# Top-16 attention stage: values and row sums from two sets of products in one layout, normalised on VectorE

**Profiler page.** How to read it: one execution, slowest core, us unless ns; L and a number is a source line. 1 busy time by engine, 2 the same in 40 slices (tenths; PEclk the granted TensorE clock), 3 DMA queues, 4 the chain that set the end, 5 groups by cost and what they waited for, 6 DMA issues and landing times. The chain is left out here.

```text
span 12898.9 us, 221391 instructions
## 1 busy us (share of the span) xinstructions
PE 9440.9 (73%) x62287; PEld 7052.5 (55%) x62287; DVE 7584.8 (59%) x19547; ACT 5808.5 (45%) x14503; POOL 5351.6 (41%) x6317
## 2 busy tenths in 40 slices
PE   6666666666666688888888788888878888872673
PEld 3455555555555466666666555555555555672442
DVE  8788888888888433333333577777753333337613
ACT  1454545454545344444444455555543333441521
POOL 3444444444444211111111688888851111110273
PEclk9788888888888788888988999999986666785687
DMA  2000000000000000000000000000000000010133
GB/s 82 3 3 3 3 3 3 3 3 3 3 3 3 9 8 8 8 8 8 8 8 8 2 0 0 0 0 0 0 1 0 0 0 0 27 49 0 24 55 95
DMA packets 122609, 142.67 MB, mean 11 GB/s; under 512 B 17063, under 2 KB 107687, under 8 KB 122407
## 3 DMA queue, kind: packets, MB, share of 16 engines
q1 hardware_dynamic: 89687, 106.23, 2.7%
q0 software_dynamic: 30976, 24.53, 1.4%
q10 hardware_dynamic: 1872, 11.08, 0.2%
HBM read 84.42 MB, written 57.36 MB: 11 GB/s over the span
## 5 line engine op out<-in xcount | busy, mean ns | idle before, releaser
L671 DVE TENSOR_TENSOR_SCAN mam_dB<-mam_dA,mam_dB 128x1360 f32<-128x1360 f32 x512 | 1623.3, 3190 | 29.6 <-DVE mam_dB L660 29.3
L520 PE MATMUL mam_py<-mam_dA,ident 128*128 128x338 f32 x4096 | 1267.6, 454 | 0.0
L590 ACT ACTIVATE mam_dA<-mam_delta,mam_A 128x338 f32<-128x338 f32 x2048 | 1010.4, 569 | 542.0 <-PE mam_py L520 540.8
L437 POOL TENSOR_TENSOR mam_dA<-mam_dB,mam_brow 128x1014 f32<-128x1014 f32 x256 | 552.7, 2159 | 1341.9 <-DVE mam_dB L671 1306.6
L520 PEld LDWEIGHTS mam_py<-mam_dA,ident 128*128 128x128 f32 x4096 | 737.8, 190 | 323.4 <-issue 30.0
L476 PE MATMUL mam_pa<-mam_u_,mam_wdt 128*128 128x169 f32 x1024 | 335.5, 508 | 704.9 <-DVE mam_u_ L628 704.9
L1735 ACT ACTIVATE top_ex<-top_psc,top_nm 128x169 f32<-128x169 f32 (+1 forms) x1408 | 494.8, 398 | 665.6 <-POOL top_nm L1610 665.5
L1617 POOL TENSOR_SCALAR top_left<-top_left 128x338 f32<-128x338 f32 (+1 forms) x768 | 763.8, 995 | 61.4 <-DVE top_left L1824 1.4
L583 ACT ACTIVATE mam_brow<-mam_pb 128x507 f32<-128x507 f32 x512 | 298.9, 584 | 1085.1 <-PE mam_pb L491 1085.1
L1812 DVE MAX8 top_m<-top_psc 128x8 f32<-128x169 f32 (+1 forms) x1408 | 413.0, 331 | 619.2 <-POOL top_ex L1624 603.6
L1651 PE MATMUL top_psc<-top_kk,top_qb 128*128 128x169 f32 (+1 forms) x2816 | 595.8, 332 | 151.4 <-ACT top_ex L1735 149.9
(11 more groups left out here) (487 smaller groups left out, 25792.1 us busy)
## 6 DMA issues: line engine op xcount, KB each, us to landing
tok_xo<-in_xoff SPq DMA_DIRECT2D x64, 196.0 KB, 2.4
moe_table<-gt_rows SPq DMA_DIRECT2D x13, 936.0 KB, 3.7
tok_xb<-in_xbase SPq DMA_DIRECT2D x64, 169.0 KB, 2.3
mamba_out<-mam_mo SPq DMA_DIRECT2D x128, 84.5 KB, 1.8
att_ma<-mamba_out SPq DMA_DIRECT2D x128, 84.5 KB, 1.9
att_mb<-mamba_out SPq DMA_DIRECT2D x128, 84.5 KB, 1.9
moe_acc<-gt_accs SPq DMA_DIRECT2D x13, 832.0 KB, 3.7
ln_x<-moe_acc SPq DMA_DIRECT2D x13, 832.0 KB, 6.4
```

Of the source, the lines that this page charges most:

```text
L437: nc.gpsimd.tensor_tensor(dA[:, :, n0:n0 + n, 1:LT], dB[:, :, n0:n0 + n, 1:LT], across(brow[:, u, 0:n, :], 1, HALF), ALU.mult).then_inc(ai ...
L520: last = nc.tensor.matmul(py[:, 0:HALF, :], c.ident[:, :], dA[:, :, n_, 1:LT], start=(n_ == 0), stop=(n_ == S - 1))
L590: nc.scalar.activation(dA[:, :, n, 1:LT], delta[:, s], ACT.Exp, scale=A[:, n:n + 1]).then_inc(das["da"], 1)
L671: last = nc.vector.tensor_tensor_scan(flat(dB), flat(dA), flat(dB), 0.0, ALU.mult, ALU.add)
```

**Starting point.**

- time, median of 3 runs: 12928.18 us (12914.89 to 12934.74)
- profiled execution: 12900.66 us, span 12898.9 us
- whole kernel, busy: PE 9440.9, DVE 7584.8, ACT 5808.5, POOL 5351.6 us
- copy of `po` to `au` (L1784), 128 times: first start 7222.5 us, last start 9541.4 us
- top-16 stage, 7200 to 9560 us, busy: POOL 2095.22, PE 1897.25, DVE 1665.25, ACT 1289.70 us
- DMA queues, whole kernel: 2.7%, 1.4%, 0.2% of 16 engines' span

**Computes.**

```python
x = x + conv3(x)                         # depthwise, along the tokens
q, k, v = split(x @ qkv_w.T + qkv_b)     # per head [169, 16]
logits = einsum('bmd,bpd->bmp', q * scale, k)
_, idx = top_k(logits, 16)
k_sel, v_sel = gather(k, idx), gather(v, idx)
attn = softmax(einsum('bmd,bmkd->bmk', q * scale, k_sel), axis=-1)
out = einsum('bmk,bmkd->bmd', attn, v_sel)
return concat_heads(out) @ wo_w.T + wo_b
```

**Modification.** Values and sums no longer share the columns of one product. `vlo` and `vhi` now hold 16 columns of values and 16 of zeros, with the odd heads shifted by 16 columns, so that even and odd heads of a pair accumulate into the 32 partitions that belong to the pair. A second set of products with the constant `ones` in place of the values gives the row sums in the same layout, in the other half of `po`. Copy, permutation and the swapped weights `wox` go; Ln and Exp work on one half of `po`; the product moves from GpSimd to VectorE, which reads `po` directly; the projection is one product instead of two. A block with eight loads of `wox` goes from the set-up.

```diff
-        vlo, vhi = sb("vlo", [P, 2, NH * 32]), sb("vhi", [P, 2, NH * 32])
+        vlo, vhi, ones = sb("vlo", [P, 2, 288]), sb("vhi", [P, 2, 288]), sb("ones", [P, 2, 32])
...
-            @block.sync
-            def _(sp):
-                for j in range(4):
-                    for x in range(2):
-                        h = 2 * j + x
-                        sp.dma_start(wox[32 * j:32 * j + 16, x, :], c.dram["wo2"][16 * h:16 * h + 16, :]).then_inc(pre["w"], 16)
-                        sp.wait_ge(pre["w"], 64 + 16 * h)
...
-                    nc.vector.tensor_copy(sel[:, :].rearrange("p (j x d) -> p j x d", x=2, d=16)[:, :, x, :], swap[:, :, 1, :])
+                    nc.vector.memset(ones[:, x, 16 * x:16 * x + 16], 1.0)
...
-                dve.wait_ge(pre["w"], 64 + 16 * 7)
-                nc.vector.tensor_reduce(wm2[:, :], wox[:, :, :], AX.X, ALU.add).then_inc(pre["mean"], 1)
+                nc.vector.tensor_reduce(wm2[:, :], wo[:, :], AX.X, ALU.add).then_inc(pre["mean"], 1)
...
         def finish (GpSimd)
-                    yield 8.3
-                    pool.wait_ge(r["rz"], m + 1)
-                    pool.wait_ge(r["xc"], m)
-                    nc.gpsimd.tensor_tensor(at[:, :, :], au[:, :, :], rz[:, :, :], ALU.mult).then_inc(r["at"], 1)
...
         def finish (TensorE)
-                    pe.wait_ge(r["lnz"], m)
-                    for x in range(2):
-                        for keys, v, n in ((lo, vlo, P), (hi, vhi, KHI)):
-                            for j in range(4):
-                                h = 2 * j + x
-                                last = nc.tensor.matmul(po[32 * j:32 * j + 32, x, 0:NT], v[0:n, s, 32 * h:32 * h + 32],
-                                                        keys[0:n, s, h * NT:(h + 1) * NT], start=(n == P), stop=(n == KHI))
+                    pe.wait_ge(r["at"], m)
+                    for z in range(2):
+                        for x in range(2):
+                            for keys, v, n in ((lo, vlo, P), (hi, vhi, KHI)):
+                                for j in range(4):
+                                    h = 2 * j + x
+                                    w = ones[0:n, x, :] if z else v[0:n, s, x * P + 32 * j:x * P + 32 * j + 32]
+                                    last = nc.tensor.matmul(po[32 * j:32 * j + 32, z, 0:NT], w, keys[0:n, s, h * NT:(h + 1) * NT],
+                                                            start=(x == 0 and n == P), stop=(x == 1 and n == KHI))
                     last.then_inc(r["pv"], 1)
-                    yield 7.2
-                    pe.wait_ge(r["au"], m + 1)
-                    nc.tensor.matmul(po[:, :, 0:NT], sel[:, :], au[:, :, :], start=True, stop=True).then_inc(r["zs"], 1)
                     yield 9.5
                     pe.wait_ge(r["at"], m + 1)
                     pe.wait_ge(r["hs"], m)
-                    for x in range(2):
-                        nc.tensor.matmul(fa[:, 0:NT], wox[:, x, :], at[:, x, :], start=(x == 0), stop=False)
+                    nc.tensor.matmul(fa[:, 0:NT], wo[:, :], at[:, :], start=True, stop=False)
...
         def finish (ScalarE)
-                    nc.scalar.activation(au[:, :, :], po[:, :, 0:NT], ACT.Copy).then_inc(r["au"], 1)
-                    yield 7.6
-                    act.wait_ge(r["zs"], m + 1)
-                    nc.scalar.activation(rz[:, :, :], po[:, :, 0:NT], ACT.Ln).then_inc(r["lnz"], 1)
+                    nc.scalar.activation(rz[:, :], po[:, 1, 0:NT], ACT.Ln).then_inc(r["lnz"], 1)
                     act.wait_ge(r["lnz"], m + 1)
-                    nc.scalar.activation(rz[:, :, :], rz[:, :, :], ACT.Exp, scale=-1.0).then_inc(r["rz"], 1)
+                    nc.scalar.activation(rz[:, :], rz[:, :], ACT.Exp, scale=-1.0).then_inc(r["rz"], 1)
...
         def finish (VectorE)
-                    yield 0
+                    yield 8.9
+                    dve.wait_ge(r["rz"], m + 1)
+                    dve.wait_ge(r["xc"], m)
+                    nc.vector.tensor_tensor(at[:, :], po[:, 0, 0:NT], rz[:, :], ALU.mult).then_inc(r["at"], 1)
```

More of the change, by code:

```diff
@@ L1495, in top_attention_stage @@
         ps = lambda n, s: ctx.enter_context(nc.psum_tensor("top_" + n, s, F32))
-        names = ["hp", "qk", "q", "k", "qb", "v", "vkept", "pv", "au", "zs", "lnz", "rz", "at", "xc", "sq", "var", "lnv", "rstd", "hs"]
+        names = ["hp", "qk", "q", "k", "qb", "v", "vkept", "pv", "lnz", "rz", "at", "xc", "sq", "var", "lnv", "rstd", "hs"]
         r = Round(nc, "top", names, 1)
@@ L1504, in top_attention_stage @@
         bq, bk, bv, bo, cbo = (small[:, k:k + 1] for k in range(5))
-        wm2 = small[:, 6:8]
+        wm2 = small[:, 6:7]
         cent = sb("cent", [P, P])
@@ L1514, in top_attention_stage @@
         lo, hi = sb("lo", [P, 2, ROWS]), sb("hi", [KHI, 2, ROWS])
-        au, rz, at = sb("au", [P, 2, NT]), sb("rz", [P, 2, NT]), sb("at", [P, 2, NT])
+        rz, at = sb("rz", [P, NT]), sb("at", [P, NT])
         sq, rs = sb("sq", [P, NT]), sb("rs", [P, NT])
-        wox, sel = sb("wox", [P, 2, P]), sb("sel", [P, P])
         pp, fa, po = ps("pp", [P, 512]), ps("fa", [P, 512]), ps("po", [P, 2, 256])
@@ L1533, in _ @@
                 nc.gpsimd.memset(hmask[:, :], 0.0)
-                nc.gpsimd.memset(vlo[:, :, :], 1.0)
-                nc.gpsimd.memset(vhi[:, :, :], 1.0)
-                nc.gpsimd.memset(wox[:, :, :], 0.0)
+                nc.gpsimd.memset(vlo[:, :, :], 0.0)
+                nc.gpsimd.memset(vhi[:, :, :], 0.0)
+                nc.gpsimd.memset(ones[:, :, :], 0.0)
                 nc.gpsimd.memset(hp[:, :], 0.0)
@@ L1542, in top_attention_stage @@
         with nc.Block() as block:
-            @block.sync
-            def _(sp):
-                for j in range(4):
-                    for x in range(2):
-                        h = 2 * j + x
-                        sp.dma_start(wox[32 * j:32 * j + 16, x, :], c.dram["wo2"][16 * h:16 * h + 16, :]).then_inc(pre["w"], 16)
-                        sp.wait_ge(pre["w"], 64 + 16 * h)
             @block.vector
             def _(dve):
-                swap = c.ident[:, :].rearrange("p (j x d) -> p j x d", x=2, d=16)
                 for x in range(2):
-                    nc.vector.tensor_copy(sel[:, :].rearrange("p (j x d) -> p j x d", x=2, d=16)[:, :, x, :], swap[:, :, 1, :])
+                    nc.vector.memset(ones[:, x, 16 * x:16 * x + 16], 1.0)
                 for j in range(4):
@@ L1574, in _ @@
                 dve.wait_ge(pre["mean"], 3)
-                nc.vector.tensor_tensor(wox[:, :, :], wox[:, :, :], across(wm2[:, :], 2, P), ALU.subtract)
+                nc.vector.tensor_scalar(wo[:, :], wo[:, :], wm2[:, :], None, ALU.subtract)
             @block.tensor
@@ L1765, in prepare @@
                     for rows, v, at_ in ((P, vlo, 0), (KHI, vhi, P)):
-                        last = nc.scalar.activation(v[0:rows, s, :].rearrange("p (h d) -> p h d", d=32)[:, :, 0:16],
-                                                    pp[0:rows, at_:at_ + P].rearrange("p (h d) -> p h d", d=16), ACT.Copy)
+                        dst = v[0:rows, s, :].rearrange("p (x y) -> p x y", y=144)[:, :, 0:P]
+                        dst = dst.rearrange("p x (j d) -> p x j d", d=32)[:, :, :, 0:16]
+                        last = nc.scalar.activation(dst, pp[0:rows, at_:at_ + P].rearrange("p (j x d) -> p x j d", x=2, d=16), ACT.Copy)
                     last.then_inc(r["vkept"], 1)
```

**Predicted.** GpSimd was taken to bound the stage: about 1.3 us an image off it, a few tenths lost, leaves 17.15 us, 140 us over 128 images; with the set-up's 8.06 us together 148 us, so 12780 us, range 12735 to 12890 us.

**After the run.** New time over old: 0.9864, so faster.

The changed kernel takes 12746.42 us (median of 4 runs, 12725.1 to 12769.71) beside 12921.53 us of the kernel before on the same chip: a ratio of 0.9864, 95% interval 0.9839 to 0.9889, that is 175 us less. The profiled execution took 12725.1 us, its span is 12723.2 us, 175.7 us less than that of before.

The account below looks back on a forecast made before the run.

Parts of the forecast that it names:

- 0.91 us of work and 0.38 us of waiting, all on the engine that sets the pace: Top-16 stage: moving the product frees GpSimd of both; with the small gap behind each instruction, about 1.3 us an image.
- The set-up: Set-up of the stage: no longer waits 8.06 us for the loads of the swapped weights.
- TensorE about where it was, but nearly full: TensorE in the stage: doubled products add, permutation and one projection product go; some 15.2 us an image.
- The mis-sized term: VectorE's piece waits ahead of the fourth group, ending near 8416.1 as GpSimd asks; a few tenths lost, 17.15 us an image.
- The way to the other side: VectorE's wait closes a loop; were it 2 us longer, 18.7 us an image, about 12980 us; slower by over 0.2%: 0.14.
- The loop from VectorE's wait back to itself: Fourth group, masks, transposes, doubled products, reciprocal, next fourth group: counted at 16.7 us.

**Why the prediction was right, and where its size was off.**

The kernel was predicted at 12780 us, in a range of 12735 to 12890 us, and took 12746.42 us, beside 12921.53 us of the kernel before.

**The main cause.** GpSimd sets the pace of the top-16 stage, and the change takes 1.30 us an image off it: 18.26 us an image became 16.96 us, 166 us over 128 images. Moving the product alone from GpSimd to VectorE, with all the rest as before, gave the same pace, 16.97 us, and 12770.87 us beside 12945.1 us of the kernel before in the same rounds. Giving GpSimd a product of the old size back in the changed kernel, one that waits for nobody, cost 0.95 us an image and made it 12882.52 us; the other 0.35 us, by difference, were GpSimd's wait for the reciprocal, which the trace of before shows as 0.38 us. So the step "0.91 us of work and 0.38 us of waiting, all on the engine that sets the pace" held in both parts.

**The set-up.** It was put at 8.06 us for the loads of the swapped weights that are no longer waited for; it gave 7.8 us.

**TensorE about where it was, but nearly full.** The first half held: 14.76 us of work an image became 14.68 us, though 15.2 us had been forecast. The terms were as counted, 1.7 us more for the doubled products and some 1.2 us less for the permutation and one projection product; that the rest of TensorE's work came out 0.5 us lower stays open. The second half had no weight: with half of the doubled products left out, TensorE had 27 us in 360 less to do, and an image still took 17.02 us (12783.0 us beside 12945.1 us of the kernel before).

**The mis-sized term.** The prediction took a few tenths as lost, 17.15 us an image, because VectorE waits for the reciprocal ahead of the fourth group, which "would end near 8416.1, just about when GpSimd" asks for it. Nothing was lost. The reciprocal came 5.30 us after the products began, where 5.6 us had been counted (8407.81 to 8413.4). Ln and Exp on half the width took 0.30 and 0.35 us in place of 0.45 and 0.49 us, which is about the difference; the prediction doesn't say with which it had counted. So the fourth group ended 0.38 us before GpSimd came to it, and GpSimd waited for nobody. The missing 0.19 us an image are 24 us of the 34 us by which the forecast was too high; the medians of the kernel before, 12928.18 and 12921.53 us, differ by another 7 us.

**The way to the other side.** The loop from VectorE's wait back to itself was named as the strongest way to a slower kernel and counted at 16.7 us; by the 0.38 us that were left it is about 16.6 us. It is real, and the place in VectorE's list keeps it harmless: with the product one group earlier, one number changed and no work added, the kernel took 13103.62 us, 1.15% above the kernel before, with GpSimd waiting 2.6 us an image for VectorE. Ahead of that run one more group in the loop had been put at 2.43 us, 19.0 us an image; it took 19.25 us where TensorE's granted clock was 0.91 to 1.00, and 20.88 us in the images where it was about 0.84. VectorE's wait of 3.1 us an image costs nothing where it stands, since it only uses up time by which VectorE would run ahead.

**What the rest of the change brought.** Doubled products, one layout, no copy and no permutation changed the pace by nothing that these runs can tell (16.96 beside 16.97 us); only the 8 us of the set-up came from there.

The Trainium skill (GPSIMD Engine Reference, section 4.1, Engine selection) sends elementwise products to VectorE and calls GpSimd about twice as slow for two inputs. The trace agrees in direction: the same product of 338 elements a partition took 915 ns on GpSimd (kernel before) and 580 ns on VectorE (the kernel with the product alone moved), a ratio of 1.58. The Trainium skill (Perfetto Trace Analysis, Identifying the Most-Contended Engine) picks the engine to relieve, among VectorE, ScalarE and GpSimd, by its share of busy time. Here that holds within the stage, where GpSimd was busy for 90% of the time, and not over the whole kernel, where it stood at 41%, the lowest of these three.

**What to carry to other kernels.**

Look for the pace-setting engine by stage, as the one with short gaps only, for which the others stand: here work taken off it was worth its whole duration, wait included, and work that the others got was free, since they had time over. Where an engine with time over runs its list in order, the place of a waiting piece decides: compute when the piece behind it is asked for, and put the wait ahead of work that is not yet due.

**What the runs showed of the hardware.**

The pace-setting engine did not show as full here: with no wait in its list, GpSimd was busy for 328.82 us of 360, 91%, the rest being the small gaps between its instructions (1.47 us an image). A reading of "9% idle" there would be wrong.

With VectorE's product one place earlier in its list, TensorE's granted clock in the stage fell, stretch by stretch, to 0.86, where the changed kernel had 1.00 (start:end, length, busy us with instructions of PE, PEld, DVE, ACT, POOL, then granted clock, DMA share and GB/s):

```profile
7300.00:7500.00 200.00, 163.77 (x1396) 115.15 (x1397) 135.86 (x699) 97.56 (x327) 158.82 (x238) 0.94 0.00 0
7500.00:7700.00 200.00, 167.82 (x1380) 119.55 (x1379) 131.67 (x680) 95.11 (x320) 154.62 (x230) 0.89 0.00 0
7700.00:7900.00 200.00, 171.00 (x1364) 123.91 (x1362) 127.10 (x655) 91.71 (x310) 149.82 (x223) 0.86 0.00 0
```

Between the levels of 1.2 and 2.4 GHz such a value means that part of the stretch ran at the lower one. TensorE was busy for 82% of the first of these stretches (163.77 of 200 us), beside 87% in the changed kernel (311.65 of 360). Why the clock fell was not tested, and the busy share alone doesn't explain it: with half the products left out TensorE was busy for 79% (285.04 of 360), at a clock of 0.98. A group's score products then took up to 1.50 us, as the first line shows; in the changed kernel they took 0.84 us, the second line.

```profile
8415.25 1.50 PE L1636 MATMUL top_psc<-top_kk,top_qb 128*128 128x169 f32 x4
```

```profile
8407.12 0.84 PE L1636 MATMUL top_psc<-top_kk,top_qb 128*128 128x169 f32 x4 [0.46 <-ACT top_ex L1718]
```

What the lower clock cost can be read from this trace: images at a granted clock of about 0.84 took 20.88 us (86 of 127), those at 0.91 to 1.00 took 19.25 us (40), so 1.6 us an image. GpSimd waited for q in the first kind alone: there the products for q and k took 2.67 to 3.2 us in place of 1.88 us.
